# A decoder layer on one core: the instruction order of the last two batches, rearranged

**Profile.** How to read it: one execution, slowest core, us unless ns; L and a number is a source line. 1 busy time by engine, 2 the same in 40 slices (tenths; PEclk the granted TensorE clock), 3 DMA queues, 4 the chain that set the end, 5 groups by cost and what they waited for, 6 DMA issues and landing times.

```text
span 581.3 us, 16683 instructions
## 1 busy us (share of the span) xinstructions
PE 557.2 (96%) x5608; PEld 472.8 (81%) x5608; DVE 463.9 (80%) x1071; ACT 342.9 (59%) x842; POOL 411.1 (71%) x555
## 2 busy tenths in 40 slices
PE   7989999999999999999999999979999999999993
PEld 6767788788888888888878878758989899999993
DVE  2878999999999999999999989876556556556574
ACT  1456666666676665766766666546655455555551
POOL 4446675677877777678678776766787778668685
PEclk9999999999999999999999999969999999999998
DMA  7473233334235235134334222104334323334210
GB/s 215 157 265 87 50 89 93 79 90 131 45 105 149 45 88 148 45 80 130 89 82 123 86 61 62 30 9 121 85 84 112 82 79 90 90 81 114 64 56 2
DMA packets 78852, 53.65 MB, mean 92 GB/s; under 512 B 39206, under 2 KB 71338, under 8 KB 78768
## 3 DMA queue, kind: packets, MB, share of 16 engines
q1 hardware_dynamic: 73424, 43.90, 28.8%
q0 software_dynamic: 5344, 8.67, 5.1%
HBM read 40.55 MB, written 14.13 MB: 94 GB/s over the span
## 4 chain that ended last, share of the span: by engine, by line
PE 58%; POOL 16%; issue 15%; DVE 6%; POOLq 2%; DMA 1%; ACT 1%; SPq 0%; DVEq 0%; ACTq 0%
PE ps_r L830 16%; PE ps_r L748 13%; PE ps_r L815 5%; PE ps_r L910 5%; PE ps_s L770 5%; POOL out L1617 5%; POOL rs L1625 4%; POOL xg L1611 4%; PE ps_s L761 3%; PE ps_r L803 3%; PE ps_r L887 3%; PE ps_r L905 2%; PE ps_r L912 2%; DVE prob L1157 1%; POOL prob L1504 1%
## 5 line engine op out<-in xcount | busy, mean ns | idle before, releaser
L1504 POOL TENSOR_TENSOR prob<-prob,rden 128x616 f32<-128x616 f32 (+1 forms) x96 | 138.3, 1445 | 60.2 <-DVE rden L1178 59.6
L1007 ACT COPY probT<-ps_r 128x512 f32<-128x512 f32 x192 | 86.8, 480 | 42.0 <-PE ps_r L748 40.6
L1146 DVE TENSOR_REDUCE mx<-ps_s 128x8 f32<-128x616 f32 (+1 forms) x96 | 88.6, 923 | 17.3 <-PE ps_s L761 11.5
L1027 ACT ACTIVATE prob<-prob 128x616 f32<-128x616 f32 (+1 forms) x96 | 79.4, 833 | 35.5 <-DVE prob L1157 35.4
L1166 DVE TENSOR_REDUCE den<-prob 128x8 f32<-128x616 f32 (+1 forms) x96 | 88.6, 923 | 8.0 <-ACT prob L1027 6.8
L1157 DVE TENSOR_TENSOR prob<-ps_s,mx 128x616 f32<-128x616 f32 (+1 forms) x96 | 89.8, 936 | 5.7 <-PE ps_r L748 4.2
L748 PE MATMUL ps_r<-ident,prob 128*128 128x128 f32 (+1 forms) x576 | 88.2, 281 | 2.5 <-POOL prob L1504 1.9
L964 PEld LDWEIGHTS ps_s<-xgT,w1b 128*128 128x128 f32 x720 | 87.1, 192 | 2.4 <-issue 0.3
L964 PE MATMUL ps_s<-xgT,w1b 128*128 128x128 f32 x720 | 87.9, 275 | 0.2 <-ACT xgT L1112 0.2
L980 PE MATMUL ps_r<-w2s,hT 128*128 x360 | 85.3, 380 | 1.3 <-DVE yb L1407 1.1
L748 PEld LDWEIGHTS ps_r<-ident,prob 128*128 128x128 f32 (+1 forms) x576 | 66.4, 142 | 16.8 <-issue 9.1
(11 more groups left out here) (159 smaller groups left out, 1005.2 us busy)
## 6 DMA issues: line engine op xcount, KB each, us to landing
w1s<-in_w SPq DMA_DIRECT2D x28, 256.0 KB, 2.8
w2s<-in_w SPq DMA_DIRECT2D x28, 256.0 KB, 3.0
b2r<-in_b SPq DMA_DIRECT2D x45, 128.0 KB, 3.2
xT<-in_x_cols SPq DMA_DIRECT2D x16, 256.0 KB, 3.7
xres<-in_x SPq DMA_DIRECT2D x16, 256.0 KB, 3.1
x_rows<-x2s SPq DMA_DIRECT2D x32, 128.0 KB, 2.7
token_lists<-w1s SPq DMA_DIRECT2D x3, 1024.0 KB, 5.7
xkT<-in_xk_cols SPq DMA_DIRECT2D x16, 128.0 KB, 2.8
```

Of the source, the lines that this page charges most:

```text
L1007: nc.scalar.copy(probT[0:rows, par, first:last], src[0:rows, 0:last - first]).then_inc(pT_copied[kind].sem, 1)
L1027: nc.scalar.activation(prob[:, n % 3, 0:width], prob[:, n % 3, 0:width], ACT.Exp, scale=SCALE).then_inc(exp_done[kind].sem, 1)
L1146: nc.vector.tensor_reduce(m, s, axis=AX, op=ALU.max).then_inc(max_done[kind].sem, 1)
L1504: nc.gpsimd.tensor_tensor(p, p, rden[:, par, 0:heads, None].to_broadcast([P, heads, width]), ALU.mult).then_inc(scaled[kind].sem, 1)
```

**Starting point.**

| | before |
|---|---|
| time, median of 3 (lowest to highest) | 586.07 us (585.94 to 589.16) |
| profiled execution, its own time | 582.97 us |
| its span | 581.3 us |
| TensorE (PE) busy | 557.2 us, 96% of the span |
| VectorE (DVE) busy | 463.9 us, 80% |
| GpSimd (POOL) busy | 411.1 us, 71% |
| ScalarE (ACT) busy | 342.9 us, 59% |

**Reference program.**

```python
x = _layernorm(x + attn(x, W_qkv, W_out))          # 16 heads of 16, segments of 128, 64 keys each
x = _layernorm(x + xattn(x, ctx, Wq, bq, ...))     # 16 heads of 16, 77 context keys
x = _layernorm(x + ffn(x, router_w, w1, b1, w2, b2))

def ffn(h, ...):                                   # 14 experts, D=256, F=512, top 1
    logits = x @ router_w
    assignments = argmax(logits); weights = softmax(logits)[assignments]
    sel = (gelu(x @ w1[e] + b1[e]) @ w2[e] + b2[e])[assignments]
    return sel * weights
```

**Modification.** The three tail lists of TensorE, ScalarE and VectorE are put in another order. No step is added or removed; GpSimd's and the DMA queue's lists stay. VectorE's less_max comes closer behind its max; layer norm, routing and planning steps of it come later; ScalarE's copies of the logits (rt) come sooner; TensorE's probT, attend, tot and spr groups change places. The set HELD names waits that another wait implies and that are not issued; it is adapted to the new order (`bank:tot0`, `act_probT.2:50`, `dve_reciprocal.2:3`, `dve_sum.2:5`, `dve_take.4:ox0` are new in it, `bank:ox1`, `dve_route.5` and `dve_sum.2:4` are no longer).

The part of each list that runs where batch 15's cross-attention does, old and new:

```diff
 PE_LAST
-            attend1:15 oa0:15 oa1:15 probT20:14 probT21:14 scores5:14 probT30:14 probT31:14 vx0:15 attend2:14
-            x1T0:15 attend3:14 qx0:15 ox0:14 scores2:15 probT40:14 probT41:14 probT50:14 probT51:14 scores3:15
-            scores4:15 attend4:14 attend5:14 scores5:15 spr0:0 probT20:15 probT21:15 probT30:15 attend2:15
-            ox1:14 probT31:15 probT40:15 attend3:15 probT41:15 probT50:15 probT51:15 ox0:15 attend4:15
+            scores3:14 ox1:13 probT10:15 tot0:0 scores4:14 probT11:15 attend0:15 attend1:15 oa0:15 oa1:15 probT20:14
+            probT21:14 scores5:14 probT30:14 attend2:14 vx0:15 probT31:14 attend3:14 x1T0:15 qx0:15 ox0:14 scores2:15
+            probT40:14 probT41:14 probT50:14 probT51:14 scores3:15 attend4:14 scores4:15 spr0:0 scores5:15 attend5:14
+            probT20:15 probT21:15 ox1:14 attend2:15 probT30:15 probT31:15 attend3:15 probT40:15 probT41:15 probT50:15
 ACT_LAST
-            probT01:15 exp2:14 exp3:14 probT10:15 probT11:15 take_o0:15 take_o1:15 probT20:14 probT21:14
-            probT30:14 exp4:14 probT31:14 vx0:15 exp5:14 x1T0:15 take_o2:14 rt0:13 take_o3:14 qx0:15 rt1:13
-            exp2:15 probT40:14 probT41:14 probT50:14 probT51:14 take_o4:14 exp3:15 exp4:15 probT20:15 take_o5:14
+            probT10:15 probT11:15 take_o0:15 take_o1:15 rt0:13 probT20:14 exp4:14 probT21:14 take_o2:14 probT30:14
+            exp5:14 probT31:14 vx0:15 take_o3:14 x1T0:15 rt1:13 qx0:15 probT40:14 probT41:14 exp2:15 take_o4:14
+            probT50:14 exp3:15 exp4:15 probT51:14 probT20:15 take_o5:14 exp5:15 rt0:14 probT21:15 probT30:15
 DVE_LAST
-            stats20:13 r_pick0:11 mean20:13 max3:14 less_max3:14 ox1:13 plan0:0 sum2:14 sum3:14 reciprocal2:14
-            reciprocal3:14 plan1:0 max4:14 plan2:0 less_max4:14 oa0:15 plan3:0 stats21:13 r_place0:11 oa1:15
-            stats10:15 stats11:15 mean10:15 mean21:13 max5:14 mean11:15 plan4:0 r_gate0:11 less_max5:14 ln10:15
-            ln11:15 sum4:14 reciprocal4:14 sum5:14 plan5:0 plan6:0 reciprocal5:14 r_max0:13 ln20:13 r_is_max0:13
-            plan7:0 plan8:0 ox0:14 max2:15 less_max2:15 stats20:14 r_weigh0:13 max3:15 ln21:13 mean20:14
-            less_max3:15 sum2:15 max4:15 plan9:0 plan10:0 plan11:0 reciprocal2:15 less_max4:15 sum3:15
-            reciprocal3:15 r_first0:13 max5:15 less_max5:15 plan12:0 r_onehot0:13 sum4:15 prepare0:0 sum5:15
+            sum0:15 r_gate_sum0:11 reciprocal0:15 ox0:13 sum1:15 max2:14 reciprocal1:15 less_max2:14 r_pick0:11
+            stats20:13 r_place0:11 max3:14 mean20:13 less_max3:14 sum2:14 ox1:13 reciprocal2:14 plan0:0 max4:14
+            sum3:14 plan1:0 stats21:13 reciprocal3:14 less_max4:14 oa0:15 plan2:0 oa1:15 stats10:15 mean21:13
+            stats11:15 mean10:15 max5:14 mean11:15 less_max5:14 sum4:14 ln10:15 plan3:0 reciprocal4:14 ln11:15 sum5:14
+            plan4:0 reciprocal5:14 plan5:0 r_max0:13 ln20:13 r_is_max0:13 r_gate0:11 r_weigh0:13 ox0:14 plan6:0
+            max2:15 stats20:14 less_max2:15 plan7:0 plan8:0 ln21:13 plan9:0 r_first0:13 max3:15 plan10:0 less_max3:15
+            sum2:15 reciprocal2:15 max4:15 plan11:0 less_max4:15 r_onehot0:13 sum3:15 reciprocal3:15 mean20:14 sum4:15
+            max5:15 plan12:0 less_max5:15 reciprocal4:15 ox1:14 sum5:15 ln20:14 reciprocal5:15 wd:0 prepare0:0
...
```

More of the change, by code:

```diff
@@ L33 @@
     "act_gate_exp.2", "act_gelu.1", "act_logits.1", "act_logits.2", "act_probT.2:00", "act_probT.2:10",
[L34 to L42, removed]
@@ L43 @@
-    "pe_hidden.1", "pe_job.5", "pe_scores.1:2", "pool_enter.1", "pool_enter.2", "pool_kblk.2", "pool_kxblk.2",
-    "pool_pow.1", "pool_route.2", "pool_route.4", "pool_rstd.3", "pool_rstd.4", "pool_rstd.5", "pool_x1r.1",
-    "sp_routing.1", "sp_routing.3", "sp_routing.4", "sp_routing.6", "w1_copy.1:0",
+    "act_probT.2:20", "act_probT.2:30", "act_probT.2:40", "act_probT.2:50", "act_rows.1", "act_take.2",
+    "act_take.3", "act_take.4", "act_take.5", "act_take.7", "act_take.8", "act_take_o.2", "act_take_o.3",
@@ new lines @@
+    "bank:attend5", "bank:bo0", "bank:k0", "bank:qx0", "bank:spr0", "bank:tot0", "bank:wr1", "bank:wr2",
+    "dve_layernorm.2", "dve_layernorm.3", "dve_less_max.2:3", "dve_max.2", "dve_mean.2", "dve_plan.1:10",
+    "dve_plan.1:6", "dve_prepare.1", "dve_prepare.2", "dve_prepare.3", "dve_prepare.4", "dve_reciprocal.2:1",
+    "dve_reciprocal.2:2", "dve_reciprocal.2:3", "dve_route.2", "dve_route.20", "dve_route.21", "dve_route.22",
+    "dve_route.23", "dve_route.24", "dve_route.25", "dve_route.8", "dve_router.1:2", "dve_stats.2",
@@ new lines @@
+    "dve_sum.2:0", "dve_sum.2:1", "dve_sum.2:2", "dve_sum.2:3", "dve_sum.2:5", "dve_take.4:oa0",
+    "dve_take.4:oa1", "dve_take.4:ox0", "dve_take.5", "dve_tile.10", "dve_tile.11", "dve_tile.12",
+    "dve_tile.13", "dve_tile.7", "pe_hidden.1", "pe_job.5", "pe_scores.1:2", "pool_enter.1", "pool_enter.2",
+    "pool_kblk.2", "pool_kxblk.2", "pool_pow.1", "pool_route.2", "pool_route.4", "pool_rstd.3", "pool_rstd.4",
+    "pool_rstd.5", "pool_x1r.1", "sp_routing.1", "sp_routing.3", "sp_routing.4", "sp_routing.6", "w1_copy.1:0",
@@ L345, in decoder_layer @@
         PE_LAST = """
[L346 to L350, removed]
-            attend1:15 oa0:15 oa1:15 probT20:14 probT21:14 scores5:14 probT30:14 probT31:14 vx0:15 attend2:14
-            x1T0:15 attend3:14 qx0:15 ox0:14 scores2:15 probT40:14 probT41:14 probT50:14 probT51:14 scores3:15
-            scores4:15 attend4:14 attend5:14 scores5:15 spr0:0 probT20:15 probT21:15 probT30:15 attend2:15
-            ox1:14 probT31:15 probT40:15 attend3:15 probT41:15 probT50:15 probT51:15 ox0:15 attend4:15
-            attend5:15 rows:0 rk0:13 hid:0 rows:1 ox1:15 hid:1 y:0 rows:2 rows:3 y:1 hid:2 tot0:1 rk0:15 rows:4
-            hid:3 y:2 spr0:1
+            probT51:12 qx0:13 probT00:14 attend5:12 scores2:13 probT01:14 ox1:12 scores3:13 attend0:14 probT10:14
+            k0:15 probT11:14 scores4:13 q0:15 attend1:14 scores5:13 oa0:14 probT20:13 probT21:13 oa1:14 scores0:15
+            vx0:14 probT30:13 probT31:13 attend2:13 kx0:14 probT40:13 probT41:13 probT50:13 attend3:13 scores1:15
+            attend4:13 x1T0:14 ox0:13 qx0:14 scores2:14 probT51:13 v0:15 rk0:11 attend5:13 probT00:15 probT01:15
+            scores3:14 ox1:13 probT10:15 tot0:0 scores4:14 probT11:15 attend0:15 attend1:15 oa0:15 oa1:15 probT20:14
+            probT21:14 scores5:14 probT30:14 attend2:14 vx0:15 probT31:14 attend3:14 x1T0:15 qx0:15 ox0:14 scores2:15
+            probT40:14 probT41:14 probT50:14 probT51:14 scores3:15 attend4:14 scores4:15 spr0:0 scores5:15 attend5:14
+            probT20:15 probT21:15 ox1:14 attend2:15 probT30:15 probT31:15 attend3:15 probT40:15 probT41:15 probT50:15
+            ox0:15 probT51:15 attend4:15 attend5:15 rows:0 rk0:13 hid:0 rows:1 ox1:15 hid:1 y:0 rows:2 rows:3 y:1
+            hid:2 tot0:1 rk0:15 rows:4 hid:3 y:2 spr0:1
         """
@@ L373, in decoder_layer @@
         ACT_LAST = """
-            probT11:14 exp3:13 gate_exp0:11 k0:15 rt0:12 take_o1:14 q0:15 exp4:13 probT20:13 rt1:12 exp5:13
-            probT21:13 vx0:14 probT30:13 probT31:13 take_o2:13 kx0:14 probT40:13 probT41:13 probT50:13
-            take_o3:13 take_o4:13 exp0:15 x1T0:14 probT51:13 exp1:15 qx0:14 v0:15 take_o5:13 probT00:15
-            probT01:15 exp2:14 exp3:14 probT10:15 probT11:15 take_o0:15 take_o1:15 probT20:14 probT21:14
-            probT30:14 exp4:14 probT31:14 vx0:15 exp5:14 x1T0:15 take_o2:14 rt0:13 take_o3:14 qx0:15 rt1:13
-            exp2:15 probT40:14 probT41:14 probT50:14 probT51:14 take_o4:14 exp3:15 exp4:15 probT20:15 take_o5:14
-            exp5:15 probT21:15 take_o2:15 probT30:15 wa:0 rt0:14 probT31:15 probT40:15 probT41:15 take_o3:15
-            probT50:15 probT51:15 wa:1 rows:0 gate_exp0:13 rt1:14 take_o4:15 take_o5:15 rows:1 gelu:0 rt0:15
-            gelu:1 rt1:15 rows:2 rows:3 wa:2 wa:3 gelu:2 gate_exp0:15 wa:4
+            k0:15 probT11:14 exp3:13 q0:15 rt0:12 exp4:13 take_o1:14 probT20:13 exp5:13 probT21:13 vx0:14 probT30:13
+            probT31:13 take_o2:13 kx0:14 probT40:13 probT41:13 take_o3:13 gate_exp0:11 probT50:13 rt1:12 x1T0:14
+            exp0:15 exp1:15 qx0:14 take_o4:13 probT51:13 v0:15 probT00:15 take_o5:13 exp2:14 probT01:15 exp3:14
+            probT10:15 probT11:15 take_o0:15 take_o1:15 rt0:13 probT20:14 exp4:14 probT21:14 take_o2:14 probT30:14
+            exp5:14 probT31:14 vx0:15 take_o3:14 x1T0:15 rt1:13 qx0:15 probT40:14 probT41:14 exp2:15 take_o4:14
+            probT50:14 exp3:15 exp4:15 probT51:14 probT20:15 take_o5:14 exp5:15 rt0:14 probT21:15 probT30:15
+            probT31:15 take_o2:15 wa:0 take_o3:15 probT40:15 probT41:15 probT50:15 probT51:15 gate_exp0:13 wa:1 rows:0
+            rt1:14 take_o4:15 take_o5:15 gelu:0 rows:1 gelu:1 rt0:15 rt1:15 rows:2 wa:2 wa:3 rows:3 gate_exp0:15
+            gelu:2 wa:4
         """
@@ L403, in decoder_layer @@
         DVE_LAST = """
[L404 to L408, removed]
@@ L414, in decoder_layer @@
```

(20 more changed lines are left out.)

**Predicted.** Neither engine was taken as saturated where the change acts, with TensorE the busiest behind it. From 586.1 us, 2.0 us of idle time and 1.5 us for the clock came off, giving 582.6 us, range 577.5 to 587.0.

**Outcome.** New time over old: 1.0067, so slower.

| | before | after |
|---|---|---|
| time, median (lowest to highest), 23 runs each | 585.75 us (581.64 to 589.16) | 589.19 us (587.45 to 593.13) |
| ratio to before, 95% interval | | 1.0067 (1.005 to 1.0084), about 3.9 us more |
| profiled execution, its own time | 582.97 us | 589.11 us |
| its span | 581.3 us | 587.3 us |
| TensorE busy | 557.2 us | 559.3 us |

The account below looks back on a forecast made before the run.

Parts of the forecast that it names:

- The sum began at the ring: Batch 15's cross-attention: scores, maximum, difference, next scores share one buffer; savings were counted from there, 2.0 us of TensorE idle time.
- The 2.0 us of the ring: Batch 15's cross-attention: TensorE idle time saved by the new order, counted as 0.4 + 0.7 + 0.9 = 2.0 us.
- The small gaps between maximum and difference: VectorE, third and fourth cross-attention units of batch 15: difference directly behind its maximum, saving 0.35 us for each.
- The prediction's strongest other side: Softmax sum ahead of batch 15's first layer norm, copy uncovered: later ring, earlier clock fall, about 588.5 us; no own chance.
- Logits copied sooner: Logits copied ahead of the query projection's copy remove VectorE's 1.59 us wait; about 0.4 us expected to reach the ring.
- The planning transpose: Moved up with the scaling, so that the last difference, which waited 1.32 us for transposes, gets them sooner.
- The clock: TensorE's low clock during batch 15's cross-attention: full speed would save 3.6 us; given a little under one half, 1.5 us.
- what TensorE gains or loses here reaches the end: Behind batch 15's cross-attention TensorE is the busiest engine, so what it gains there carries to the end; no separate size.

**Why the prediction was wrong.**

The prediction was 582.6 us, from 577.5 to 587.0, against 585.75 before; the kernel took 589.19. The main cause of the outcome: ahead of batch 15's cross-attention the new order makes TensorE wait, so that its first scores begin 2.77 us later, counted from the start of the changed lists. With the new order only up to the transposes of x1 of batch 15 (its first layer norm's output, which the query projection and then those scores need) the kernel took 588.6 us (ratio 1.0047), with the new order only behind them 586.38 us (1.0011).

- **The sum began at the ring.** This step failed. The softmax units of batch 15's cross-attention share one scores tile, so each goes round a ring: scores, maximum, difference, next scores. The prediction counted 2.0 us that the ring would save, and took its start as given. It starts 2.77 us later.
- **The 2.0 us of the ring.** This term failed too. From its first scores to its last the ring takes 7.82 us, against 8.22 before, 0.40 less. With the new order only ahead of batch 15's transposes, so that the ring keeps its old order, it takes 7.86: 0.36 us come from scores that took 0.54 us at full clock where they had taken 0.90 at the low one, because the clock fell later. The small gaps between maximum and difference did close for the second and third unit of the ring, from 0.33 and 0.35 us to 0.04 and 0.04, and new waits took it back.
- **The risk was named, and left above the range.** The prediction's strongest other side, at 588.5 us, was that a softmax sum ahead of batch 15's first layer norm, and no group left to cover the copy between its transposes and the query projection, put the ring off by a microsecond or more, and that the clock then fell sooner. It got no chance of its own; 588.5 us is 0.5% above before and so counted as within 1%, but it lay above the range's end of 587.0. The first part happened: the sum's 0.78 us stand ahead of both norms. The second shows as a wait of 0.67 us but cost little: from the transposes to the query projection it takes 1.33 us, against 1.35 before, and with attend3:14 (an attention group of batch 14) put back between them the transposes just waited 0.84 us for VectorE and the first scores began 0.17 us sooner. The third did not happen: the clock fell 6.0 us behind the ring's first scores, 5.3 before. And about 2.1 us of the traced loss lie behind the ring, where the prediction counted nothing. So that 588.5 is near 589.19 is partly luck.
- **Where the 2.77 us go.** 1.18 us are lost up to the output projection of batch 15's self-attention. There v0:15 (a projection of batch 15) had stood between the query projection of batch 14 and its scores, where TensorE's matmul rows before have no wait of more than 0.1 us, and now it waits 0.93 us. The other 1.61 us are lost from that projection to the transposes, on VectorE: a planning step of 1.21 us between the two halves of the residual sum, and the softmax sum ahead of the norms.
- **Which list.** VectorE's own part is shown: two kernels with VectorE's new list and TensorE's and ScalarE's old order up to the x1 transposes of batch 15 began batch 15's scores 1.6 us late, with all three lists new it is 2.77 us, so by the difference the other two lists add 1.1 us. Putting back only TensorE's two groups, v0:15 and attend3:14, won nothing (589.07 us), because the transposes then waited 0.84 us for VectorE, and v0:15 waited 1.08 us for a bank that a copy moved on ScalarE had not freed. With both groups back, that copy back too, the two norms ahead of the softmax sum again and the planning step behind them (seven moves in all, on the three engines), 2.0 of the 2.77 us were back in the trace, and about 1.2 us in time (588.88 us). Part of the gain went to the clock, whose low level lasted 17.1 us in that trace instead of 10.2.
- **"Logits copied sooner", 0.4 us.** VectorE's wait of 1.59 us for them went, and 1.25 us for the next TensorE group came in its place. The ring's first maximum does begin 0.61 us behind the start of its scores instead of 0.98, about what was booked. But a layer norm step of batch 14 (stats20:14, 0.42 us) now stands between that maximum and its difference, and the difference begins 1.90 us behind the scores, as before (1.89).
- **The planning transpose.** Moving it ahead of the last scores was booked as a gain for the last difference, whose wait fell from 1.32 to 0.92 us. But the transpose waits 1.18 us for VectorE's plan_f, and the last scores stand behind it: a new wait in the ring. It costs what the order had won one round earlier: against the same ring in its old order, the second round is 0.25 us shorter and the third 0.21 us longer.
- **The clock.** 1.5 us were booked for a clock that might stay up. It fell as before: from the 5 us windows, what full speed would save is (1 - 0.56) x 3.82 + (1 - 0.50) x 4.28 + (1 - 0.91) x 4.18 = 4.2 us, and before (1 - 0.61) x 3.75 + (1 - 0.50) x 4.21 + (1 - 0.87) x 4.92 = 4.2 us. Over all runs the product of time and granted clock rose by 4.0 us, from 577.1 to 581.1, while the rest, what the low clock took, stayed at 8.6 and 8.4.
- **Not looked at: the far end of the lists.** ScalarE's first GELU (gelu:0) put ahead of the second expert tile's copy (rows:1) costs 1.1 us between the first and third expert tile. With that pair alone put back the trace has 9.65 us there, as before (9.66), instead of 10.73, and the product of time and granted clock falls by 1.1 us, while the interval of the time itself (588.58 us) is too wide to tell. And 1.05 us go between the last scores and the first expert tile; that piece was not taken apart.

That what TensorE gains or loses here reaches the end held: the difference is 3.42 us at the first expert tile and 4.97 at the last expert matmul.

What stays open is why the low clock lasts longer in some orders (13.7 and 17.1 us instead of 10.2). From 380 to 385 us TensorE was idle for 3.2 and 3.1 us in the two kernels with VectorE's new list and the others' old order, for 2.9 us with seven moves undone, and for 2.1 us in the change; no run varied that alone. The small terms are read from one traced execution of each kernel.

**What to carry to other kernels.**

In a fixed order of steps, a group that stands between a step and what needs its copy can be doing work: before moving it, look at what the engine then waits for, and on all engines at once. One such group put back on TensorE alone only met the next wait, and brought 1.1 us in the trace once ScalarE's list had its old order there too. A new wait is not by itself a loss: it costs only if what stands behind it was ready sooner. When a reordering speeds up a loop, follow the chain that feeds its first step back through the new lists before counting what the loop saves. And compare the loop at the same clock. A small VectorE step put into a chain can be priced by what GpSimd is running beside it: here the same step took 0.23 to 1.21 us.

**What the runs showed of the hardware.**

VectorE's planning shift of 128x28 elements took 1.21 us beside GpSimd's x1r and ended with it (370.87 and 370.83 us). With VectorE's list new throughout and the others new only behind batch 15's transposes it took 0.42 us and ended with a GpSimd scale (369.46 and 369.43 us). With seven moves undone it took 0.23 us, beside two short GpSimd instructions (0.84 us together). A layer norm of 128x256 took 1.24 us beside a 1.22 us GpSimd scale (376.89 to 378.13, and 376.77 to 377.99), against 0.41 us elsewhere:

```profile
376.77 1.22 POOL L1502 TENSOR_TENSOR prob<-prob,rden 128x616 f32<-128x616 f32 x1 [0.22 <-DVE rden L1176]
376.89 1.24 DVE L1225 TENSOR_SCALAR x2s<-sum,mv,rstd 128x256 f32<-128x256 f32 x1
```

The Trainium skill, "SBUF — State Buffer", section "SBUF: two separate sides", says that VectorE in some modes and GpSimd share a port pair as an exclusive lock, and that whoever comes second is blocked for the other's whole instruction. By that rule the two rows are one wait each, and this trace agrees: both VectorE steps end within 0.15 us of the end of the GpSimd instruction that started first.

The granted clock went to 0.50, which is 1.2 of 2.4 GHz, in every traced order, behind a stretch in which TensorE was idle for much of its time (2.14 us of the 5 from 380 to 385 us after the change, 1.87 of the 5 from 375 to 380 before it), and it stayed there while TensorE was 4.28 of 5 us busy. With VectorE's new list alone it read 0.50 while TensorE was 4.84 of the 5 us from 390 to 395 busy, and stayed there until 402 us. The Trainium skill, "TensorE: Matmul & The Clock Gate", section "What's actually happening", says that the clock is passed in full or halved by how busy TensorE has just been; the rows agree with the fall, and by their busy time alone they do not tell when it rises. How long the low level lasted differed between orders, 10.2, 13.7 or 17.1 us in the traces, and with it up to 2.4 us of the mean time.
